# Attention of two transformer blocks: heads in 32-row slots, score products as row tiles in plain fp32

## The edit

Each head now has a slot of 32 rows in plain fp32, with 16 channels, one row for the negated maximum (beside a row of ones for the keys) and zeros. Four heads fill the 128 partitions, and the score products use 32-row slices of the array (row tiles), with two heads alternating between two PSUM banks in the first product and four heads over four banks in the transposed one. The maxima are written into the queries' slots, and the queries are transposed a second time with them (`shifted_queries`, `q2`), so that the transposed product already holds the shift; the fp32r parts, the `sel` product and the transpose of the maxima are gone. One exponential covers two heads. Ten instead of twenty 128x128 transposes fill the heads of a stage in block 0 (sixteen as before in block 1); eight more in each stage are the second transpose. Values and queries have two buffers, and the loops over items are written out in all engines; the MLP keeps its products. The core of the diff:

```diff
...
-SLOT = 64
-STACK = 3 * D
+SLOT = 32
...
+            def take_shifted(k, g):
+                act.wait_ge(xb_written, XI["shifted", k, g] + 1)
+                nc.scalar.activation(q2[:, g % 2, :], ps[:, XB, 0:T], ACT.Copy).then_inc(xb_taken, 1)
+            def exps(k, g):
+                cols, scale = ((3 * P, D ** -0.5), (2 * T, 1.0))[layer(k)]
+                for a in range(2):
+                    act.wait_ge(st_written, 2 * (NG * k + g) + a + 1)
+                    nc.scalar.activation(prob[:, g % 2, 2 * a:2 * a + 2, 0:cols], ps[:, TB + 2 * a:TB + 2 * a + 2, 0:cols],
+                                         ACT.Exp, scale=scale).then_inc(exp_done, 1)
...
-            def put_stack(step, source, dst, hi2, lo_at=None):
-                hi = dst(0)
-                step(nc.vector.tensor_copy(hi.bitcast(f32r), source))
-                last = nc.vector.tensor_copy(dst(hi2), hi)
-                if lo_at is not None:
-                    last = nc.vector.tensor_tensor(dst(lo_at), source, hi, ALU.subtract)
-                return last
...
-            def norm_stack(t, step):
-                step(nc.vector.tensor_tensor(
-                    qk_b[:, t, :].rearrange("p (h d) -> p h d", d=D), qk[:, t, :].rearrange("p (h d) -> p h d", d=D),
-                    rs[:, t, :].unsqueeze(2).to_broadcast([P, 2 * H, D]), ALU.mult))
-                src_q = qk_b[:, t, 0:C].rearrange("p (h d) -> p h d", d=D)
-                src_k = qk_b[:, t, C:2 * C].rearrange("p (h d) -> p h d", d=D)
-                put_stack(step, src_q, slots(t, 0, H), 2).then_inc(stack_ready[1], 1)
-                put_stack(step, src_k, slots(t, H, H), 1).then_inc(stack_ready[1], 1)
-            def maxima(i, L, g, uses):
-                for n in uses:
-                    s = S_USES[L] * g + n
-                    dve.wait_ge(s_done[L], i * S_ALL[L] + s + 1)
-                    heads, t, nh = score_use(L, g, n)
-                    nc.vector.tensor_reduce(negmax[:, heads:heads + nh, t],
-                                            ps[:, SB + s % 2, :].rearrange("p (h k) -> p h k", h=nh),
-                                            AX.X, ALU.max, negate=True).then_inc(max_done[L], 1)
-            def cut_maxima(i, L, g):
-                dve.wait_ge(max_done[L], i * S_ALL[L] + S_USES[L] * (g + 1))
-                nm = negmax[:, GROUP * g:GROUP * (g + 1), :].rearrange("p h t -> p t h")
-                nc.vector.tensor_copy(m_parts[:, g, :, :, 0].bitcast(f32r), nm).then_inc(max_cut[L], 1)
-                dve.wait_ge(max_cut[L], i * NG + g + 1)
-                nc.vector.tensor_tensor(m_parts[:, g, :, :, 1], nm, m_parts[:, g, :, :, 0],
-                                        ALU.subtract).then_inc(m_ready[L], 1)
...
+            def norm_stack(n, t):
+                nc.vector.tensor_tensor(
+                    stack[:, n % 2, t, :, 0:D], raw[:, t, :].rearrange("p (h d) -> p h d", d=D),
+                    rs[:, t, :].unsqueeze(2).to_broadcast([P, 2 * H, D]), ALU.mult).then_inc(stack_ready, 1)
+            def maxima(k, g, heads):
+                for j in heads:
+                    use = SI["scores", k, g, j]
+                    dve.wait_ge(sb_written, use + 1)
+                    if layer(k) == 0:
+                        nc.vector.tensor_reduce(m3[:, j, :], ps[:, SB + use % 2, 0:3 * P].rearrange("p (s k) -> p s k", s=3),
+                                                AX.X, ALU.max, negate=True).then_inc(sb_taken, 1)
+                    else:
+                        nc.vector.tensor_reduce(stack[:, k % 2, :, GROUP * g + j, D],
+                                                ps[:, SB + use % 2, :].rearrange("p (t k) -> p t k", t=NT),
+                                                AX.X, ALU.max, negate=True).then_inc(sb_taken, 1)
+                if layer(k) == 0 and heads[-1] == GROUP - 1:
+                    dve.wait_ge(sb_taken, SI["scores", k, g, GROUP - 1] + 1)
+                    nc.vector.tensor_tensor(
+                        stack[:, k % 2, :, GROUP * g:GROUP * (g + 1), D].rearrange("p t j -> p j t"),
+                        m3[:, :, 0:2], m3[:, :, 0:3:2], ALU.min).then_inc(m_ready, 1)
...
+            def transposed_block(n, bank, at, first):
+                for t in range(NT):
+                    last = tr(ps[:, bank, at * T + t * P:at * T + (t + 1) * P],
+                              stack[:, n % 2, t, first:first + GROUP, :].rearrange("p h s -> p (h s)"), ident[:])
+                return last
...
+            def late_fill(n, f):
+                if n > 0:
+                    pe.wait_ge(exp_done, 2 * (NG * n - 1) + f // 2 + 1)
+                blocks = (GROUP * f, H + GROUP * f) if layer(n) == 1 else ((4, 8), (12,))[f - 1]
+                for at, first in enumerate(blocks):
+                    last = transposed_block(n, TB + f, at, first)
+                last.then_inc(fill_written, 1)
+            def scores(k, g, pair, masked):
+                if g == 0:
+                    pe.wait_ge(xb_taken, XI["fill", k] + 1)
+                else:
+                    pe.wait_ge(fill_taken, fills_until(k, late_fill_of(k, g)))
+                banks = [take_sb("scores", k, g, j) for j in pair]
+                L = layer(k)
                 if L == 0:
+                    for bank in banks:
+                        mm(ps[:, bank, 0:3 * P], ident_b[:], hide[:, 0, :], start=True, stop=False)
+                elif masked:
+                    for bank in banks:
+                        for a, part in enumerate((bias_hi, bias_lo)):
+                            mm(ps[:, bank, :], ident_r[:], part[:, 0].rearrange("p t k -> p (t k)"), start=a == 0, stop=False)
+                opened = L == 0 or masked
+                for t in range(NT):
+                    col, keys = ((0, P), (P, T))[t] if L == 0 else (t * T, T)
+                    for bank, j in zip(banks, pair):
+                        last = mm(ps[:, bank, col:col + keys], qk[slot(j), 2 * g, t * P:(t + 1) * P],
+                                  qk[slot(j), key_at(k, g), 0:keys], start=not opened, stop=not opened or t == NT - 1)
+                        if t == NT - 1:
+                            last.then_inc(sb_written, 1)
+            def shifted_queries(k, g):
+                if layer(k) == 0:
+                    pe.wait_ge(m_ready, NG * k + g + 1)
+                else:
+                    pe.wait_ge(sb_taken, SI["scores", k, g, GROUP - 1] + 1)
+                take_xb("shifted", k, g)
+                transposed_block(k, XB, 0, GROUP * g).then_inc(xb_written, 1)
+            def scores_T(k, g, masked):
+                L = layer(k)
+                pe.wait_ge(xb_taken, XI["shifted", k, g] + 1)
+                if k + g > 0:
+                    pe.wait_ge(exp_done, 2 * (NG * k + g))
+                if g == 0:
+                    pe.wait_ge(fill_taken, fills_until(k, LATE_FILLS[L]))
                 if L == 0:
+                    for j in range(GROUP):
+                        mm(ps[:, TB + j, 0:3 * P], ident_b[:], hide[:, 1, :], start=True, stop=False)
                 elif masked:
+                    for j in range(GROUP):
                         for a, part in enumerate((bias_hi, bias_lo)):
+                            mm(ps[:, TB + j, :], ident_r[:], part[:, 1].rearrange("p t q -> p (t q)"), start=a == 0, stop=False)
+                opened = L == 0 or masked
+                for kt in range(NT):
+                    col, q0 = ((0, 0), (T, P))[kt] if L == 0 else (kt * T, 0)
+                    for j in range(GROUP):
+                        last = mm(ps[:, TB + j, col:col + T - q0], qk[slot(j), key_at(k, g), kt * P:(kt + 1) * P],
+                                  q2[slot(j), g % 2, q0:T], start=not opened, stop=not opened or kt == NT - 1)
+                        if kt == NT - 1 and j % 2 == 1:
+                            last.then_inc(st_written, 1)
...
-            def transposed_maxima(i, L, g, before):
-                pe.wait_ge(m_ready[L], i * NG + g + 1)
-                if g == 0 and before is not None:
-                    pe.wait_ge(o_ready[before[0]], before[1] * NG + NG - 1)
-                if g == 1 and before is not None:
-                    pe.wait_ge(oc_ready[before[0]], before[1] + 1)
-                if g == 3:
-                    pe.wait_ge(o_ready[L], i * NG + 1)
-                for at, t in enumerate((0, 1, 1) if L == 0 else (0, 1)):
-                    last = tr(ps[0:2 * GROUP, MB, at * P:(at + 1) * P],
-                              m_parts[:, g, t].rearrange("p h a -> p (h a)"), ident[:])
-                last.then_inc(mT_done[L], 1)
...
-                    mm(bank[:, 0:3 * P], sel[:, j, :], mT[:, g % 2, :], start=False, stop=False)
...
-                    mm(bank, sel[:, j, :], mT[:, g % 2, 0:T].unsqueeze(1).to_broadcast([P, 2, T]),
-                       start=not masked, stop=False)
...
+            def unit(k, masked):
+                n, nn, p = k + 1, k + 2, k - 1
+                shifted_queries(k, 0)
```

(238 more changed lines are left out.)

1187 lines of the change are left out of this document (452 added, 735 removed).

## The computation

```python
# block 0: modulated layer norm, 4 key/value heads shared by 4 query heads each, rotary positions, fixed sparse mask
h = ln(x) * (1 + scale) + shift                    # scale, shift from cond @ W_ada.T
q = rope(h @ Wq.T);  k = rope((h @ Wkd.T) @ Wku.T);  v = (h @ Wkd.T) @ Wvu.T
scores = einsum('bhtd,bhsd->bhts', q, k_exp) / sqrt(16);  scores = where(mask, -inf, scores)
x = x + softmax(scores) @ v_exp  -> heads joined -> @ Wo.T
# block 1: 16 key heads, queries and keys normed per head, then an MLP
q, k, v = (ln(x) * (scale1 + 1) + shift1) @ Wqkv.T + bias
scores = einsum('bhqd,bhkd->bhqk', q / |q| * sm, k / |k|) + attn_bias
x = x + ((softmax(scores) @ v) -> heads joined -> @ Wproj.T + bproj) * gamma1
x = x + (gelu((ln(x) * (scale2 + 1) + shift2) @ Wfc1.T + bfc1) @ Wfc2.T + bfc2) * gamma2
```

## Where the time went without the edit

| what | value |
| --- | --- |
| time, median of 3 (lowest to highest) | 373.59 us (372.16 to 374.1) |
| the profiled execution: its time / its span | 372.59 us / 370.8 us |
| TensorE matmul (PE) busy | 314.4 us, 85% of the span |
| TensorE weight load (PEld) busy | 250.0 us, 67% |
| VectorE (DVE) busy | 246.4 us, 66% |
| ScalarE (ACT) busy | 176.4 us, 48% |
| GpSimd (POOL) busy | 78.6 us, 21% |
| chain that ended last, shares by engine | PE 50%, DVE 21%, issue 15%, ACT 8%, POOL 3% |
| mean granted TensorE clock, share of full speed | 0.959 |

### Profiler output for the unedited kernel

The page is one execution under the profiler, slowest core; times in us unless marked ns, Lnnn a source line. Parts: engine busy times, 40 slices in busy tenths (PEclk is TensorE's granted clock), DMA queues, the critical chain, the costliest instruction groups (busy, mean ns, idle before and its releaser), DMA issues.

```text
span 370.8 us, 6695 instructions
## 1 busy us (share of the span) xinstructions
PE 314.4 (85%) x2282; PEld 250.0 (67%) x2282; DVE 246.4 (66%) x737; ACT 176.4 (48%) x368; POOL 78.6 (21%) x79
## 2 busy tenths in 40 slices
PE   1797948859899895997989699969997798999996
PEld 1535737657777684786767476846685675989995
DVE  4187996465754944386947675867586664878873
ACT  1113524444546552554675376627663764623530
POOL 7000160246010001313330333123312300211100
PEclk9998997969999996999999999989998999999999
DMA  6906400030000000000000000000000000000000
GB/s 204 373 30 168 147 0 2 1 113 3 2 0 0 0 0 4 2 1 2 1 2 0 2 2 2 0 0 2 0 0 0 2 2 0 2 15 15 29 30 28
DMA packets 7994, 10.97 MB, mean 30 GB/s; under 512 B 1424, under 2 KB 6800, under 8 KB 7840
## 3 DMA queue, kind: packets, MB, share of 16 engines
q1 hardware_dynamic: 7264, 10.54, 8.6%
q10 hardware_dynamic: 704, 0.08, 0.2%
HBM read 9.56 MB, written 1.06 MB: 29 GB/s over the span
## 4 chain that ended last, share of the span: by engine, by line
PE 50%; DVE 21%; issue 15%; ACT 8%; POOL 3%; DMA 1%; SPq 0%; DVEq 0%; POOLq 0%; ACTq 0%
PE ps L933 7%; PE ps L1009 6%; PE ps L1206 5%; PE ps L974 5%; PE ps L1069 4%; PE ps L1193 4%; DVE negmax L685 4%; PE ps L1050 3%; PE ps L1002 3%; ACT kz L397 2%; DVE stack L617 2%; PE ps L1039 2%; PE ps L1120 2%; PE ps L1046 2%; PE ps L1040 2%
## 5 line engine op out<-in xcount | busy, mean ns | idle before, releaser
L685 DVE TENSOR_REDUCE negmax<-ps 128x2 f32<-128x512 f32 (+1 forms) x112 | 73.7, 686 | 67.6 <-PE ps L1009 66.5
L438 ACT ACTIVATE prob<-ps 128x384 f32<-128x384 f32 (+1 forms) x128 | 67.6, 544 | 42.7 <-PE ps L1050 40.9
L1009 PE MATMUL ps<-kz,qT 128*128 128x256 f32 (+1 forms) x256 | 58.6, 341 | 1.5 <-ACT kz L397 0.9
L1050 PEld LDWEIGHTS ps<-qT,kz 128*128 128x128 f32 x256 | 49.6, 197 | 3.7 <-issue 0.7
L1009 PEld LDWEIGHTS ps<-kz,qT 128*128 128x128 f32 x256 | 43.5, 206 | 7.8 <-DVE negmax L685 1.9
L1050 PE MATMUL ps<-qT,kz 128*128 128x256 f32 (+1 forms) x256 | 48.2, 271 | 0.0
L974 PE MATMUL ps<-ident,stack 128*128 128x128 f32 x208 | 32.5, 283 | 11.2 <-POOL stack L300 5.6
L1069 PE MATMUL ps<-prob,vaug 128*32 128x256 f32 (+1 forms) x512 | 32.3, 371 | 4.0 <-issue 1.9
L390 ACT ACTIVATE qT<-ps 128x512 fp32r<-128x512 f32 x32 | 18.9, 597 | 34.7 <-PE ps L974 34.2
L974 PEld LDWEIGHTS ps<-ident,stack 128*128 128x128 f32 x208 | 23.6, 143 | 16.6 <-issue 6.3
L1040 PE MATMUL ps<-mT,sel 128*128 128x384 f32 x64 | 32.4, 506 | 0.0
(11 more groups left out here) (126 smaller groups left out, 603.7 us busy)
## 6 DMA issues: line engine op xcount, KB each, us to landing
w_ada_sb<-in_w_ada1T SPq DMA_DIRECT2D x1, 1536.0 KB
gamma<-gamma_dram SPq DMA_DIRECT2D x1, 1024.0 KB, 4.8
w_ada_sb<-in_wfc1T SPq DMA_DIRECT2D x1, 1024.0 KB, 11.5
w_ada_sb<-in_wfc2T SPq DMA_DIRECT2D x1, 1024.0 KB, 5.3
out<-xs SPq DMA_DIRECT2D x4, 256.0 KB, 2.2
xs<-in_x SPq DMA_DIRECT2D x1, 768.0 KB, 10.2
wqkv_sb<-in_wqkvT SPq DMA_DIRECT2D x2, 384.0 KB, 8.0
w_ada_sb<-in_w_adaT SPq DMA_DIRECT2D x1, 512.0 KB, 5.4
```

Of the source, the lines that this page charges most:

```text
L438: nc.scalar.activation(prob[:, g % 2, j, 0:cols], ps[:, TB + n % NTB, 0:cols], ACT.Exp, scale=D ** -0.5 if L == 0 else 1.0).then_inc(exp_d ...
L685: nc.vector.tensor_reduce(negmax[:, heads:heads + nh, t], ps[:, SB + s % 2, :].rearrange("p (h k) -> p h k", h=nh), AX.X, ALU.max, negate= ...
L1009: last = mm(bank[:, j * keys:(j + 1) * keys], qT[:, qb, t * P:(t + 1) * P], kz[:, kb, 0:keys], start=not masked, stop=not masked or j == n ...
L1050: last = mm(bank[:, col:col + q1 - q0], kz[:, kb, kt * P:(kt + 1) * P], qT[:, qb, q0:q1], start=False, stop=kt == 1)
```

## Forecast, written ahead of the run

TensorE and VectorE were expected to bound an attention stage jointly at about 27 us instead of 33; eight stages saving 6 us each give 48 us, so 373.6 - 48 = 325 us, range 297 to 362.

## Measured

Run time went up by 1.3%.

The changed kernel takes 377.6 us (median of 4, 377.17 to 379.81) beside 373.56 us of the kernel before in the same rounds: ratio 1.0126, 95% interval 1.0077 to 1.0175. It is slower by 1%, where 325 us was forecast. The profiled execution's span is 376.2 us (370.8 before), with a mean granted clock of 0.936 (0.959).

What follows compares the result with a forecast made beforehand.

Steps and rivals of the forecast that it cites:

- a plain fp32 product of 256 columns: Score products in the attention stages: 1.94 / 8 = 0.24 us each, twice the 0.12 us of an fp32r product.
- the 48 us that were forecast: Total saving over the eight attention stages, 6 us each.
- Slices of the array run side by side: Score products: row slices overlap, two abreast then four, so TensorE loses about 1.3 us a group, 5 us a stage.
- The forecast's way to end slower: Row slices do not overlap: block 1 pays 4 us a stage more, block 0 half that, about 397 us; slower, chance 0.12.
- Block 0 gains as much: Block 0's attention stages: the same TensorE gain as block 1, about 5 us a stage, there also through fewer fills.
- The splits and remainders gone from the path: Attention stages: GpSimd's remainders, for which the fills waited 2.78 us, and VectorE's splits leave the path.
- VectorE's 20 to 21 us a stage, as estimated: Attention stages: VectorE needs 21 us a stage for maxima, norm, division and rope, estimated from its busy time.
- Head and tail barely change: Outside the eight attention stages: the head and the tail, with an MLP of some 57 us, stay nearly the same.

## Looking back

### Why the prediction was wrong

**The main cause.** The forecast took a plain fp32 product of 256 columns for 0.24 us, by dividing a row of eight matmuls, 1.94 us, by eight. Those eight instructions are four products: plain fp32 is two instructions each, 0.48 us, four times the 0.12 us of fp32r. So both score products of a group of four heads in block 1, forecast at 0.96 + 0.48 = 1.44 us, took 2.98 us, about what the old products and the selecting product took together by their tightest rows (2.84 us; the difference to 1.44 is 1.40 us, where the forecast wrote 1.3). What the removed selecting product gave went into the second instruction of every score product. The run that shows it changed only the type of queries and keys to fp32r, one instruction to a product: the group fell to 1.41 us, and the kernel from 377.6 to 349.1 us. With GpSimd's bulk work moved to other times in all of them, the kernel before took 368.1 us, the changed one in plain fp32 369.3 us and in fp32r 332.2 us: between the last two of these kernels the type of the products is worth some 37 us, most of the 48 us that were forecast.

**Slices of the array run side by side: right.** Two abreast, a product takes 0.27 us, four abreast 0.13 us, beside 0.48 us on the whole array. The value products from which this was inferred were halved by the same count (sixteen instructions in 1.07 us are eight products of 0.13 us, not sixteen of 0.067), but the inference held. The forecast's way to end slower, no overlap and 397 us, did not happen.

**Block 0 gains as much: wrong.** There the sum was not done. Before, a group paid 0.33 us for the transposed maxima, 0.61 + 0.47 + 0.47 us for the first scores and 4 x 0.52 us for the transposed ones (masks included), 3.96 us. After, from the timeline at full clock, the second transpose, two first products with their masks and the transposed ones with theirs take 0.25 + 2 x 1.28 + 0.75 + 0.87 = 4.4 us. So even undisturbed a group is dearer, by 0.5 us or 2 us a stage. In the one stage that ran at full clock in both kernels with GpSimd's work moved, item 1, the change cost 3.0 us (30.4 to 33.4), 1.0 us of it in TensorE's work and 2.0 us in its waits. And at the price that the forecast had for a product, with the work moved and queries and keys in fp32r, block 0 took 129.4 us beside 133.4 us of the kernel before with the same move: 4 us saved where 24 were forecast. Block 1 fell from 141.8 to 111.9 us, 30 us where 24 were forecast.

**The splits and remainders gone from the path: half right.** They went, and the first three items of block 1 fell from 35.4, 36.6 and 36.6 to 32.7, 32.7 and 31.2 us. But waits make the smaller part of that. Before, the fills waited once a stage, 2.5 us for VectorE's splits in item 0 and 2.8 us for GpSimd's remainders in items 1 and 2. After, three second transposes in a stage wait 0.78 us each, so TensorE's idle time fell by only 1.1 us in item 0 (4.4 to 3.3). The other 1.6 us of the 2.7 are less work of TensorE (31.0 to 29.4 us at full clock), about 1 us of it, as an estimate from the distances between starts, in transposes: the fills of block 1 fell from 32 to 16 a stage, which the forecast did not count. In items 1 and 2 the clock had also fallen after GpSimd's wait (granted clock 0.95, and 1.00 after the change). TensorE, busy 29.4 of 32.7 us, was still the limit; VectorE's 20 to 21 us a stage, as estimated, did not bind.

**Missed: the waits of the second transposes.** They write the same bank of PSUM as the projections and the first fill of the next item, and wait until ScalarE has copied that out. The forecast has no term for that; in the changed kernel it comes to 14.3 us (waits for each copy: us in total, times, longest):

```profile
PE ps L889 <- ACT raw L420: 5.8, 8, 0.8
PE ps L889 <- ACT qk L428: 5.4, 7, 0.8
PE ps L889 <- ACT vraw L423: 3.1, 4, 0.8
```

No run changed them, so what they cost the total is not shown.

**Head and tail barely change: right.** Head 34.0 to 34.4 us, MLP 56.1 to 55.2 us.

**Missed: who works on SBUF at the same time.** Rope now falls where GpSimd makes the MLP weights' parts and the gated biases; it waits for them whole (3.95 us for an instruction of 0.48 us), TensorE pauses 7.6 and 5.2 us, and runs at half its clock afterwards (granted clock 0.50 for some 8 us each time). Items 1 and 2 of block 0 took 43.7 and 44.4 us, and 33.4 and 35.8 us with that work moved away; the kernel then took 369.3 us, as the work held up VectorE again where it had been put. But the kernel before paid like prices at other places: with its work moved it took 368.1 us. Without the weights' work in either, the changed kernel took 369.9 us and the one before 365.5 us. So this is a cost of both, not the reason why the change brought nothing.

**Open.** Without that work, block 0 still took 153.5 us in the changed kernel and 133.1 us in the one before, by the sums of four stages. The dearer groups make about 8 us of it, an estimate from the rows of one group. Part of the rest is time at half speed: items 1 and 3 of the changed kernel have granted clocks of 0.91 and 0.86, against 1.00 and 0.94 in the kernel before, and the same items took 3.1 and 2.9 us less, at 1.00 and 0.93, when the work was moved and not left out. In item 1 the clock fell after pauses of 0.74 and 0.56 us, which stand in both runs; in item 3 after one of 3.8 us, which stands in both kernels. Why the clock falls in one run and not in another was not isolated.

### What to carry to other kernels

Before a row's time is divided by its count, hold the count against the code: one plain fp32 product showed as two instructions here, and its price was twice the row's mean step. Slicing the array by rows brought side-by-side products, but fp32 spent the gain; in fp32r, which gives up the scores' low part, the same slices paid 6%. VectorE's maxima, which read PSUM, were not held up by GpSimd's large SBUF instructions (1.00 us for two), so the time of such work is a better place for them than rope's; no run here tried it. The place that was tried brought the same collision at the end, so a move has to be held against what VectorE does at the new time.

### What was not expected

A pause of TensorE can cost more than itself: in the changed kernel with the moved work, a wait of 2.34 us in the last stage was followed by a granted clock of 0.50 from 292 to 307 us, although TensorE was busy for 14.7 of these 15 us, and the stage lost 8.5 us. And the granted clock in the records is not the whole truth: in the changed kernel without the weights' work the clock column reads 1.00 from 37.5 to 51.4 us, while the setup product there takes 2.79 us, 1.50 us in the changed kernel. The durations have to be read beside it.
